# Eight-core two-layer block: an opening in another order, one exponential per pair of heads, squares in PSUM, 65 block maxima

## What was changed

Six things are changed together.

1. **Angles.** The positions are made on POOL with an iota, no longer loaded. They come in eight halves of 128x1024 in place of four quarters of 128x2048. POOL scales them into turns (`turns_gpsimd`), DVE takes the fraction of a turn and its absolute value with three instructions (`angle_vector`), ACT makes cosine and sine, DVE the negated sine (`negate_vector`).
2. **W_real and W_imag.** PE makes them with 32 matmuls of 32x128x128 (`tt_tensor`), and ACT evicts them with three instructions (`tt_take`), before the first tile is turned. `tt_matrix` is gone from DVE and POOL.
3. **Order.** Eight tiles are taken first; the chain to the first delta and u follows, then the other eight tiles; four halves of the angles stand at the end. The diagonal matrices are built state by state, nine on DVE and seven on POOL. The first three exp(delta A) are made in the opening, the first four rows of C are loaded there. No fence stands between opening and scan.
4. **q, k and v.** The ring has two pairs of banks in place of three; the pair that is free takes the squares of the first 23 rounding calls, one buffer in place of two in SBUF.
5. **Rounding.** One instruction makes the scale in place of two (the sign is dropped on both factors of the later products). It runs over 65, 51 or 33 numbers in place of 64, 48 or 32, and reads them as 13x5, 17x3 or 11x3 and writes them as 5x13, 3x17 or 3x11.
6. **Attention.** One exponential for both heads of a unit, with one bias for the pair.

```diff
-    act.dma_start(out=t["posb"][:], in_=P.d["pos"].broadcast_to([128, T])).then_inc(P.sem("pos_in"), 16)
...
+def decay_scalar(P, act):
+
+    a = P.t["w_acol"][:]
+    act.wait_ge(P.sem("a_in"), 16)
+    act.activation(a, a, Act.Exp)
+    act.drain()
+    act.activation(a, a, Act.Copy, scale=-1.0)
+    act.drain()
...
+def angle_vector(P, dve, k):
+
+    tn, fr = angle_half(P, "turns", k), angle_half(P, "part", k)
+    dve.wait_ge(P.sem("turns_done"), k + 1)
+    if k >= 2:
+        dve.wait_ge(P.sem("tab_done"), 2 * (k - 1))
+    dve.tensor_scalar(fr, tn, TO_WHOLE, None, Alu.add)
     dve.drain()
-    dve.tensor_scalar(kt, th, 1.0 / TWO_PI, TO_WHOLE, Alu.mult, Alu.add)
+    dve.scalar_tensor_tensor(fr, fr, TO_WHOLE, tn, Alu.subtract, Alu.subtract)
     dve.drain()
-    dve.tensor_scalar(kt, kt, TO_WHOLE, None, Alu.subtract)
-    dve.drain()
-    dve.scalar_tensor_tensor(th, kt, -TURN_HI, th, Alu.mult, Alu.add)
-    dve.drain()
-    if q >= 1:
-        dve.wait_ge(P.sem("tab_done"), 3 * q)
-    dve.scalar_tensor_tensor(r, kt, -TURN_LO, th, Alu.mult, Alu.add)
-    dve.drain()
-    dve.tensor_scalar(r, r, PI_LOW, -PI_LOW, Alu.min, Alu.max)
-    dve.drain()
-    dve.scalar_tensor_tensor(a, r, -1.0, r, Alu.mult, Alu.max).then_inc(P.sem("angle_done"), 1)
...
+    dve.tensor_scalar(tn.bitcast(U32), fr.bitcast(U32), 0x7FFFFFFF, None,
+                      Alu.bitwise_and).then_inc(P.sem("angle_done"), 1)
+
+
+def negate_vector(P, dve, k):
+    q = k // 2
+    dve.wait_ge(P.sem("tab_done"), 2 * k + 2)
+    if q == 1:
+        dve.wait_ge(P.sem("tab_out0"), 256)
+    dve.tensor_scalar(table_half(P, "nsin", k), table_half(P, "sin", k), -1.0, None,
+                      Alu.mult).then_inc(P.sem("tab_neg"), 1)
+
+
+def turns_gpsimd(P, pool, k):
+
+    q, h = k // 2, k % 2
+    if k == 0:
+        pool.wait_ge(P.sem("turns_each"), 1)
+    if k >= 2:
+        pool.wait_ge(P.sem("tab_done"), 2 * (k - 1))
+    pool.tensor_scalar(angle_half(P, "turns", k), P.t["posb"][:, h * HF:(h + 1) * HF], P.t["rp_ct"][:, q:q + 1],
+                       None, Alu.mult).then_inc(P.sem("turns_done"), 1)
...
+def tables_scalar(P, act, k):
+
+    act.wait_ge(P.sem("angle_done"), k + 1)
+    if k == 2:
+        act.wait_ge(P.sem("tab_out0"), 256)
+    act.activation(table_half(P, "cos", k), angle_half(P, "turns", k), Act.Sin, bias=math.pi / 2,
+                   scale=-2.0 * PI_LOW).then_inc(P.sem("tab_done"), 1)
+    act.activation(table_half(P, "sin", k), angle_half(P, "part", k), Act.Sin,
+                   scale=-2.0 * PI_LOW).then_inc(P.sem("tab_done"), 1)
...
+            turns_vector(P, dve)
+            angle_vector(P, dve, 0)
+        if i == 4:
+            negate_vector(P, dve, 0)
+            angle_vector(P, dve, 1)
+    lna_norm(P, dve, 0)
+    lna_norm(P, dve, 1)
+    negate_vector(P, dve, 1)
+    dve.wait_ge(P.sem("const_sp"), N_SP)
+    scan_consts(P, dve)
+    angle_vector(P, dve, 2)
+    angle_vector(P, dve, 3)
+    for i in range(8, 16):
+        lna_stats(P, dve, i)
+        if i == 9:
+            scan_u(P, dve, 0)
+    diag_vector(P, dve)
+    negate_vector(P, dve, 2)
+    negate_vector(P, dve, 3)
+    lna_norm(P, dve, 2)
+    lna_norm(P, dve, 3)
+    for k in range(4, NA):
+        angle_vector(P, dve, k)
+        if k >= 5:
+            negate_vector(P, dve, k - 1)
+    negate_vector(P, dve, NA - 1)
+    dve.wait_ge(P.sem("tab_out1"), 256)
...
+    pe.wait_ge(P.sem("tt_taken"), 3)
+    for g in range(2):
+        for i in range(4 * g, 4 * g + 4):
+            lna_turn(P, pe, i)
+        lna_project(P, pe, g)
+    pe.wait_ge(P.sem("xp_evicted"), 2)
+    scan_dt(P, pe, 0)
+    scan_uT(P, pe, 0)
+    for g in range(2, 4):
+        for i in range(4 * g, 4 * g + 4):
+            lna_turn(P, pe, i)
+        lna_project(P, pe, g)
+    pe.wait_ge(P.sem("const_sp"), N_SP)
+    pe.wait_ge(P.sem("lna_evicted"), NT)
+    pe.wait_ge(P.sem("xp_evicted"), 4)
+    pe.wait_ge(P.sem("btok_done"), 2)
...
+    tt_take(P, act, "wr_m", 0, 1.0)
+    tables_scalar(P, act, 0)
+    tt_take(P, act, "wi_m", 1, 1.0)
+    tt_take(P, act, "wn_m", 1, -1.0)
+    tables_scalar(P, act, 1)
+    for g in range(2):
         rstd_scalar(P, act, g, "lna_var", "lna_rstd")
...
+            lna_evict(P, act, i)
+        xp_evict(P, act, g)
+    btok_evict(P, act, 0)
+    scan_delta(P, act, 0)
+    tables_scalar(P, act, 2)
+    tables_scalar(P, act, 3)
+    scan_uT_evict(P, act, 0)
+    decay_scalar(P, act)
+    for g in range(2, 4):
+        rstd_scalar(P, act, g, "lna_var", "lna_rstd")
+    act.wait_ge(P.sem("dt_delta"), 1)
+    for s in range(3):
+        scan_dA(P, act, s)
+    for g in range(2, 4):
+        for i in range(4 * g, 4 * g + 4):
+            lna_evict(P, act, i)
+        xp_evict(P, act, g)
+    btok_evict(P, act, 1)
+    for k in range(4, NA):
+        tables_scalar(P, act, k)
+
...
+def diag_vector(P, dve):
+    dve.wait_ge(P.sem("btok_done"), 1)
+    for n in range(DIAG_POOL):
+        last = diag_block(P, dve, n)
+    last.then_inc(P.sem("diag0_head"), 1)
...
+    pool.drain()
+    for k in range(4):
+        turns_gpsimd(P, pool, k)
     pool.wait_ge(P.sem("btok_done"), 1)
-    pool.wait_ge(P.sem("lna_normed"), NT)
-    ident = P.t["c_identb"][:].rearrange("p (o c) -> p o c", o=1).broadcast_to([128, 16, 128])
-    for j in range(8):
-        b = P.t["btok"][:, j * 16:(j + 1) * 16].rearrange("p (n o) -> p n o", o=1).broadcast_to([128, 16, 128])
-        pool.tensor_tensor(P.t["diag0"][:].rearrange("p (n j c) -> p n j c", n=16, j=8)[:, :, j, :], ident, b, Alu.mult)
+    for n in range(DIAG_POOL, 16):
+        diag_block(P, pool, n).then_inc(P.sem("diag0_tail"), 1)
+    for k in range(4, NA):
+        turns_gpsimd(P, pool, k)
...
+    a, b = ODD[nb]
+    am, rs, odd = maxima(P, k, nb), inverses(P, k, w), maxima(P, k, a * b)
     if k >= 3:
         dve.wait_ge(P.sem("q_done"), k - 2)
     dve.tensor_reduce(am.rearrange("p (b o) -> p b o", o=1), blocks(src, w), AX, Alu.max, apply_absolute_value=True)
     dve.drain()
-    dve.tensor_scalar(ns, am, -1.0 / 6.0, -1e-12, Alu.mult, Alu.min)
-    dve.tensor_scalar(am, am, (1.0 + 2.0 ** -22) / 6.0, 1e-12, Alu.mult, Alu.max)
+    dve.tensor_scalar(odd.rearrange("p (a b) -> p a b", a=a), odd.rearrange("p (b a) -> p b a", a=a),
+                      (1.0 + 2.0 ** -22) / 6.0, 1e-12, Alu.mult, Alu.max)
     dve.drain()
...
+    if k < KD - 1:
+        return P.bank(4, 2)
     return slot(P.t["q_sq"], k % 2, 1024)
...
-    if m >= 3:
-        pe.wait_ge(P.sem("qk_evicted"), m - 2)
+    if m >= 2:
+        pe.wait_ge(P.sem("qk_evicted"), m - 1)
     for kc in range(8):
         for j in range(2):
-            mm = pe.matmul(P.bank(2 * (m % 3) + j), slot(t["wqk"], 2 * (dc % 2) + qk, 1024)[:, kc * 128:(kc + 1) * 128],
+            mm = pe.matmul(P.bank(2 * (m % 2) + j), slot(t["wqk"], 2 * (dc % 2) + qk, 1024)[:, kc * 128:(kc + 1) * 128],
...
     if V >= 2:
-        pe.wait_ge(P.sem("at_exp"), 2 * V - 2)
+        pe.wait_ge(P.sem("at_exp"), V - 1)
...
-            for hh in range(2):
-                h = 2 * (g % 8) + hh
-                act.activation(slot(P.t["prob"], (2 * V + hh) % 8, 512)[:, lo:512], P.bank(2 * (V % 2) + hh)[:, lo:512],
-                               Act.Exp, bias=P.t["shf_s"][:, c * 16 + h:c * 16 + h + 1],
-                               scale=0.125).then_inc(P.sem("at_exp"), 1)
+            act.activation(both_heads(slot(P.t["prob"], V % 4, 1024), lo), both_heads(P.bank(2 * (V % 2), 2), lo),
+                           Act.Exp, bias=P.t["shf_p"][:, g:g + 1], scale=0.125).then_inc(P.sem("at_exp"), 1)
```

363 lines of the change are left out of this document (185 added, 178 removed).

## What the kernel has to compute

```python
x = L0_attn_x                                     # (8, 2048, 1024)
xn = _layernorm(x)
x = x + _L0_attn_ref(xn, ...) + _L0_ffn_ref(xn, ...)
xn = _layernorm(x)
x = x + _L1_attn_ref(xn, ...) + _L1_ffn_ref(xn, ...)

# _L0_attn_ref: selective scan, 16 states for each of 1024 channels
xp = einsum('bsd,pd->bsp', x, W_xproj)            # 64 columns for delta, 16 for B, 16 for C
delta = softplus(einsum('bsr,dr->bsd', xp[..., :64], W_dt) + b_dt)
A = -exp(A_log)
h = h * exp(dt_t * A) + x_t * (dt_t * B_t)        # for each token; y_t = sum over n of h * C_t
return y + x * D
# _L0_ffn_ref: complex product with W_real and W_imag, each einsum('abcd,cefg->abefdg', G1, G2)
# _L1_attn_ref: 16 heads of 64, causal; q and k are rotated by
theta = pos * INV_FREQ * exp(log_scale)           # cos and sin of theta, for each head
# _L1_ffn_ref: x and all weights are rounded in blocks of 16 to the FP4 grid and scaled back
scale = maximum(max(abs(xb)) / 6.0, 1e-12); q = _GRID[searchsorted(_MID, abs(xb / scale))] * sign(xb) * scale
h = silu(xq @ wq_gate.T) * (xq @ wq_up.T);  return fp4(h) @ wq_down.T
```

## The kernel as it stood

| | us |
|---|---|
| median of 3 runs | 2116.7 (2114.77 to 2226.76) |
| the profiled execution, its time | 2122.07 |
| the profiled execution, span of its slowest core (core 0) | 2120.4 |
| spans of the eight cores | 2105.6 to 2120.4 |
| PE, DVE, ACT, POOL busy | 1585.2, 1656.5, 1131.7, 1183.2 |

### One profiled run, no edit

How to read it: one execution, slowest core, us unless ns; L and a number is a source line. 1 busy time by engine, 2 the same in 40 slices (tenths; PEclk the granted TensorE clock), 3 DMA queues, 4 the chain that set the end, 5 groups by cost and what they waited for, 6 DMA issues and landing times.

```text
span 2120.4 us, 31443 instructions; the slowest of 8 cores (2105.6 to 2120.4 us)
## 1 busy us (share of the span) xinstructions
PE 1585.2 (75%) x9349; PEld 723.1 (34%) x9475; DVE 1656.5 (78%) x1529; ACT 1131.7 (53%) x1718; POOL 1183.2 (56%) x562
## 2 busy tenths in 40 slices
PE   1314676766766762777878888877779999999999
PEld 1212443433434332333332222222224444464444
DVE  6876999999999996699987879888866888881111
ACT  1536878776566642445537788999962233330000
POOL 5147999898888880354455545655633555550000
PEclk8556889898898895888995778899978999999999
DMA  5426010132100109578443323436656333237452
GB/s 161 124 76 100 21 41 21 32 87 43 41 21 21 41 11 217 135 171 183 132 121 105 90 90 105 119 94 148 154 128 125 80 80 77 58 83 175 138 142 90
DMA packets 251656, 205.71 MB, mean 97 GB/s; under 512 B 158433, under 2 KB 207138, under 8 KB 251362
## 3 DMA queue, kind: packets, MB, share of 16 engines
q1 hardware_dynamic: 229698, 193.81, 35.0%
q0 software_dynamic: 20928, 8.72, 3.6%
q10 hardware_dynamic: 864, 1.15, 0.2%
HBM read 112.68 MB, written 58.26 MB: 81 GB/s over the span
## 4 chain that ended last, share of the span: by engine, by line
PE 36%; DVE 20%; issue 13%; ACT 9%; DVEq 8%; DMA 5%; SPq 3%; POOL 2%; POOLq 2%; ACTq 1%
PE ps L1430 13%; DVE h_s L736 11%; PE ps L1544 7%; ACT prob L1296 3%; DVEq L776 3%; PE ps L1206 3%; PE ps L1535 3%; PE ps L1227 3%; ACT dA_s L667 2%; DVEq L1086 2%; DVEq L804 2%; POOLq L212 2%; PE ps L1230 2%; DVE swp L1085 2%; PE ps L1249 1%
## 5 line engine op out<-in xcount | busy, mean ns | idle before, releaser
L749 POOL TENSOR_TENSOR hc_s<-h_s,C_b 128x1024 bf16<-128x1024 f32 x256 | 550.0, 2148 | 73.1 <-DVE h_s L736 43.7
L1296 ACT ACTIVATE prob<-ps,shf_s 128x512 bf16<-128x512 f32 (+3 forms) x640 | 351.7, 661 | 41.9 <-PE ps L1210 28.8
L788 POOL TENSOR_TENSOR q_v<-q_v,q_rs 128x1024 f32<-128x1024 f32 (+1 forms) x84 | 207.2, 2466 | 247.8 <-DVE q_rs L780 247.6
L667 ACT ACTIVATE dA_s<-delta_b,w_acol 128x1024 bf16<-128x1024 bf16 x256 | 290.6, 1140 | 92.3 <-DVE h_s L736 91.4
L824 POOL TENSOR_TENSOR q_w<-q_r,q_ns 128x1024 bf16<-128x1024 f32 (+1 forms) x132 | 249.0, 1886 | 158.0 <-DVE q_r L807 157.6
L539 PE MATMUL ps<-diag,uT_s 128*128 128x128 bf16 x2048 | 178.9, 238 | 175.8 <-DVE h_s L736 173.1
L736 DVE TENSOR_TENSOR_SCAN h_s<-dA_s,carry,ps 128x1024 f32<-128x1024 bf16 x128 | 288.5, 2322 | 8.6 <-PE ps L539 6.0
L736 DVE TENSOR_TENSOR_SCAN h_s<-dA_s,ps 128x1024 f32<-128x1024 bf16 x128 | 280.6, 2264 | 10.3 <-PE ps L539 9.4
L539 PEld LDWEIGHTS ps<-diag,uT_s 128*128 128x128 bf16 x2048 | 139.9, 107 | 289.7 <-issue 285.2
L807 DVE SCALAR_TENSOR_TENSOR q_r<-q_sq,q_v 128x1024 f32<-128x1024 f32 (+1 forms) x84 | 197.1, 2347 | 13.0 <-issue 1.5
L1206 PE MATMUL ps<-qT,kT 64*128 64x512 bf16 (+3 forms) x640 | 132.4, 405 | 83.7 <-ACT prob L1296 77.2
(11 more groups left out here) (151 smaller groups left out, 2457.7 us busy)
## 6 DMA issues: line engine op xcount, KB each, us to landing
q_v<-w_gate SPq DMA_DIRECT2D x22, 512.0 KB, 4.0
q_v<-w_up SPq DMA_DIRECT2D x22, 512.0 KB, 3.9
hq_scr<-q_w SPq DMA_DIRECT2D x40, 256.0 KB, 2.1
xa<-x SPq DMA_DIRECT2D x16, 512.0 KB, 9.8
C_b<-c_scr SPq DMA_DIRECT2D x32, 256.0 KB, 6.6
xp_s<-x SPq DMA_DIRECT2D x16, 512.0 KB, 4.1
x_scr<-xp_s SPq DMA_DIRECT2D x16, 512.0 KB, 3.2
xc<-x_scr SPq DMA_DIRECT2D x16, 512.0 KB, 11.3
```

Of the source, the lines that this page charges most:

```text
L667: act.activation(slot(t["dA_s"], s % 3, HF), slot(t["delta_b"], u % 2, HF), Act.Exp, scale=t["w_acol"][:, dc * 16 + n:dc * 16 + n + 1]).th ...
L749: pool.tensor_tensor(slot(P.t["hc_s"], s % 5, HF), slot(P.t["h_s"], s % 3, HF), slot(P.t["C_b"], n, HF), Alu.mult).then_inc(P.sem("sc_hc"), 1)
L788: pool.tensor_tensor(blocks(slot(P.t["q_v"], k % 3, 1024)[:, 0:w], w), blocks(src, w), rs, Alu.mult).then_inc(P.sem("q_v"), 1)
L1296: act.activation(slot(P.t["prob"], (2 * V + hh) % 8, 512)[:, lo:512], P.bank(2 * (V % 2) + hh)[:, lo:512], Act.Exp, bias=P.t["shf_s"][:, c ...
```

## Forecast, written ahead of the run

DVE was taken to bound the scan, PE gate, up and down, ACT and DVE the late attention, chains of waits the opening. 2122.07 - 67 - 32 - 35 = 1988, as a median 1985 us; range 1945 to 2025.

## Measured

Change in run time: -4.7%.

The changed kernel is **faster by 4.7%**: its time is 0.9529 of the kernel before, with a 95% interval from 0.9483 to 0.9575. The times that count are those of the two runs in which no die had a lower granted clock than the other, 2014.26 and 2020.7 us; 2118.9, 2119.63 and 2136.37, and with them the median of 2069.8, say nothing of the change. Predicted were 1985 us, with a range from 1945 to 2025.

The account below looks back on a forecast made before the run.

Parts of the forecast that it names:

- rival A: Rounding: the 65-number instruction waits for POOL as L777 did, only 182 ns saved a call; 2013 us, chance 0.16.
- Term 1: Opening: the first recurrence starts at 113 instead of 179.75, 67 us earlier, plus or minus 12.
- first wait of 2 to 3 us for POOL's turns: Opening, during the first eight tiles' statistics: the wait for POOL's scaled positions, taken as 2 to 3 us.
- two groups of four tiles: Opening, before the first delta's matmul: 9.8 us a group on PE and ACT, 19.6 for two.
- Nine blocks: Opening: DVE's nine diagonal blocks at 1.15 us each, 10.4 in all, with POOL's seven done before.
- tail from the last projection: End of the opening: the last four halves of the angles, 12 to 13 us, with POOL's scaling taken as 1.5.
- Term 2: q, k and v: cheaper second rounding instruction and L777 gone, -32 us; ends -15 and -40.
- I let 1.6 of 1.9 count: q and k: of 1.9 us saved on DVE, 1.6 counts in each of 16 pairs, 26 us in all.
- Term 3: Attention: one exponential a unit and L777 gone, -35 us (last chunk -17, third -13, second -5, first 0); ends -10, -50.
- B: Opening: DVE's and POOL's diagonal blocks collide and alternate, first recurrence at 130, time 2003 us; chance 0.11.
- C: Attention, chunks one and two: PE's clock may be granted higher, 25 us more, 1960 us; chance 0.11.
- D: Attention: an exponential over two banks runs at half the rate, so slower, 2200 us or so; chance 0.02.

Follow-up runs that it names:

- best3: The changed kernel with DVE scaling the positions, block maxima written as gapped rows, and transposing loads spread out; 0.9331 of the kernel before, median 1977.0 us.
- e_turns: The changed kernel with the positions scaled by DVE instead of POOL, POOL's drain gone too; 0.9449 of the kernel before.
- best_d5: The changed kernel with DVE scaling the positions, gapped rows of block maxima, and diagonal blocks divided five for DVE, eleven for POOL; 0.9389 of the kernel before.

## Looking back

### Why the prediction held in its range and where it missed

The direction, the three stages and the two that don't move were as forecast; all three terms were too large, by 27 us in sum, and the case that came was rival A with a late opening, not the forecast's. The time lies 7 us under the upper end of the range, by the width of the range and not by the terms. (1988 less 5.4 is 1983, for which 1985 was said.)

- **Term 1, -67 against -56.** The missed step is the "first wait of 2 to 3 us for POOL's turns": it was 14.66. What POOL had ahead of it was read as an iota and an instruction; the drain behind three loads was in the change and was not priced. With the drain moved that wait is 3.14 and the opening 113.7, where the forecast had 113, but that they meet is in part luck, as the other steps erred both ways. In the changed kernel two groups of four tiles took 16.7 (46.88 to 63.54 on PE), not 19.6. Nine blocks took 11.6, not 10.4: POOL's scaling ran beside them. The tail from the last projection took 16, not 12 to 13, as a scaling took 2.9 and not 1.5.
- **Term 2, -32 against -27.** The price of the second rounding instruction was right (2664 to 1224 ns). Two steps were not. L777 was to give 0.3 to 0.5 a call; beside q and k it took 0.20 and did not wait for POOL, beside v 0.61, and there the 65-number instruction, which is left, takes 0.54. And of what DVE saved, "I let 1.6 of 1.9 count" in each pair: q and k fell by 16.2 us over 16 pairs, 1.0 a pair. The chain of copy, swap and rotation took over: DVE's wait for swapped halves went from 13.7 us to 26.0 in that part. Beside v it was 10.4, not 6: DVE had been the bound there for longer. The ring of two pairs cost nothing, as taken. The term's ends do not follow from its own figures (1.9 x 23 is 44, not 40, and 1 us in each of 48 units would be 48), which bears on nothing here.
- **Term 3, -35 against -25.** The exponential has the forecast length, 1.03, and ACT's busy time fell as priced, by 18 us in the last chunk and 13 in the third. The chunks did not follow. The missed steps are two. The 65-number instruction waits like the one it replaces, rival A, which got 0.16: the gaps give 12.1 us in the attention (1.7 in the third chunk, 4.6 in the last). And -17 for the last chunk assumed that nothing else stood close behind ACT: it was -6.8, and without the turned loads in the way 6.4 more. With both mended (best3) that chunk is 16.3 shorter than before. The third gave 6.1, not 13, and 8.3 in best3. The first two gave 11.8 together where 5 was forecast, with the higher clock, so the sum missed by less than its parts.
- **Rivals.** A came, with its mechanism and nearly its time (2013), but hit for wrong reasons in two parts: its sum held the opening at -67, and it charged 8 us to q, k and v, where the gaps give nothing back (235.8 against 234.9). In the attention they give 12.1, not 17 to 20. B's mechanism is real and did not strike here. C came in part: the clock rose in the first two chunks, as it says, but they gave 7 us more than forecast and not 25. D is refuted by the 1.03 us.

**Still open** are the five us of the third chunk that neither the gaps nor the spread loads bring, what in the merged exponential raised the clock, and why core 1 lost 27 us less than core 0: seven of them are in the opening, seven in the attention, nine in gate and up, the rest in the scan.

### What to carry to other kernels

Read what an engine's program has ahead of a moved step, drains and loads included: here POOL's drain waited until its three loads had landed. A trick on an instruction's shape is to be looked for in the trace, where the instruction's length against the other engine's end shows at once whether it works. And when a full engine is relieved, follow the in-order queue that feeds its neighbours, since the next bound was there a queue of loads that nobody had called busy.

### What the runs showed of the hardware

- POOL's scaling of 1024 numbers takes 2.84 us, nearly four times DVE's 0.75 (e_turns), and its drain held it for 12 us behind three loads of its own: on every core it started 0.37 or 0.38 us behind the landing of the third.
- A short one-source instruction of DVE on plain rows (65 or 64 numbers) that starts while POOL works ends 0.04 to 0.06 us behind POOL's current instruction (400 of 400 in the attention), though it takes 0.20 when POOL is idle; with gaps in what it writes it takes 0.22 and never waits. The Trainium skill (SBUF — State Buffer, SBUF: two separate sides) calls this a lock held for the whole instruction, and these ends agree.
- Where DVE's two-source blocks (1.14 us alone) and POOL's (1.90 alone) meet, each takes 2.9: they alternate (best_d5).
- In the first chunk of the attention TensorE was granted 0.54 of its full clock with two exponentials a unit and 0.72 with one over two banks (means over the cores); undone, it was 0.56.
